# Query layer of a graph network: where the column sums over nodes without edges are made

## The diff under test

d1 no longer sums u and no longer stores TU (12 stores a block in place of 16, two steps fewer in the chain). The gathers of TU, the table UG, and l2's loading, turning, masking and summing of those rows are gone. Between l0 and l1 a 0/1 mask of the nodes without edges is made from MAP, turned on TensorE, and stored to UMD. In l2, each lane loads with every pair two blocks of u by rows from T3 (8 transfers, 256 bytes a row) and one slice of the mask; TensorE multiplies these rows, as weights, by two mask columns (16 matmuls a pair: 8 of u, 8 of u squared, each with its own 125x128 weights), ScalarE squares the rows in between and copies out four columns. These steps have a semaphore of their own, outside the lane's chain. ScalarE also makes the second of l2's two row copies out of PSUM, which VectorE made before. PACE has new lengths and lags for d1 and l2.

```diff
-    "d1": ((0, 37, 241, 278),
+    "d1": ((0, 34, 281, 315),
...
-    "l2": ((0, 182, 273, 364),
+    "l2": ((0, 144, 360, 426),
...
-        DTILE = [b[:, 512:1024] for b in BIG1]
+        UROWS = [(BIG1[l][:, 512:1024], BIG2[l][:, 0:512]) for l in range(L)]
+        MAPTILE = [b[0:MP, 0:W].bitcast(I32) for b in RW]
...
-                   *gate_steps, "u", "outT3", "us", "rows3", "uq")
+                   *gate_steps, "u", "outT3", "rows3")
...
-        P2 = Phase("l2", *edges, "tT", "cat", "own", "dT", "dm", "ds", "hold0", "dq", "hold1", "q", "qb", "kv", "qk", "vc", "logit", "lg",
+        P2 = Phase("l2", *edges, "tT", "cat", "own", "hold0", "hold1", "q", "qb", "kv", "qk", "vc", "logit", "lg",
...
@@ SyncE: d1
-                    store_rows_of(PD, l, rows_in_order(TU, node_at(b, half)), row_tile(ROWS[l], 2 * D)[:, half, :, 0:D])
...
-            run(PD, loadsD, "res1", ("rows1", stores1), ("uq", stores3))
+            run(PD, loadsD, "res1", ("rows1", stores1), ("rows3", stores3))
@@ SyncE: between l0 and l1
+            for k in range(4):
+                sp.wait_ge(map_moved[k], 16 * (NT // 4))
+            for k, b in enumerate(MAPTILE):
+                sp.dma_start(b, map_v[:, k * W:(k + 1) * W]).then_inc(pdma, 16)
             wait_phase_done(sp, P0)
+            sp.wait_ge(starts, 5)
+            sp.dma_start(UMD[:, :, :], UM[:, :, :]).then_inc(pdma, 16)
             first_credit(P1)
@@ SyncE: l2
-                load_rows(P2, l, DTILE[l][0:TE, :], UG[q, :, :])
                 loads12(P2, i, l, q, own_x2, SAME, FIRST, NEGP)
-                for half, hs in enumerate(HALF):
-                    load(P2, l, S[l][2][hs, :], mask_of(LAST, 64, q, half))
+
+            def u_rows(i, l):
+
+                sp.wait_ge(urow_steps[l], (i * UROW_STEPS) + UROWS_DONE)
+                sp.nop(nofuse=True)
+                q = pair(i, l)
+                sp.dma_start(UMQ[l][0:TE, :], UMD[:, bass.ds(q, 1), :].rearrange("p n c -> p (n c)")).then_inc(urows_in[l], 16)
+                for k, o in enumerate(UROWS[l]):
+                    rows = node_rows(T3, q * 2 + k)
+                    for ps in PARTS:
+                        for half in range(2):
+                            sp.dma_start(o[ps].rearrange("p (h j c) -> p h j c", h=2, j=J)[:, half],
+                                         rows[ps, half, :, 0:D]).then_inc(urows_in[l], 16)
+
+            def more_u(i, l):
+                if not isinstance(i, int) or i + 1 < P2.n(l):
+                    u_rows(i + 1, l)
...
+            for l in range(L):
+                sp.sem_inc(urow_steps[l], UROWS_DONE)
+                u_rows(0, l)
+            run(P2, loads2, "drn", ("den0", more_u), ("u", turned2), ("um", more2), ("rowsu", lambda i, l: store_rows(P2, T3, i, l, 2 * D)))
@@ GpSimd: l1
-                u_gather(n_)
-            u_store(NQ - 1)
@@ TensorE: between l0 and l1
+            for k in range(2 * J):
+                last = t.transpose(PA[k // J][0:TE, k % J * MP:(k % J + 1) * MP],
+                                   MX[k // 2][0:MP, k % 2 * TE:(k % 2 + 1) * TE], IDN[0:MP, 0:MP])
@@ TensorE: l2
+            def u_sums(P, i, l, place, bank_free, step, col):
+
+                if (yield P.place(place)):
+                    if not step:
+                        t.wait_ge(urows_in[l], i * (16 * 9) + 16 * 9)
+                    t.wait_ge(urow_steps[l], (i * UROW_STEPS) + (UROWS_DONE + step))
+                    after(P, i, l, bank_free, True)
+                    for c in range(2 * J):
+                        k, h, j = c // J, c // 2 % 2, c % 2 * 2
+                        m = (2 * h + k) * J + j
+                        last = mm(PB[l][:, W + col:W + col + 2], UROWS[l][k][0:TE, c % J * 128:(c % J + 1) * 128],
+                                  UMQ[l][0:TE, m:m + 2], c == 0, c == 2 * J - 1)
+                    last.then_inc(urow_steps[l], 1)
...
-                yield from pe(P, i, l, "own", lambda l: turn(PA[l], lambda j: DTILE[l][0:TE, j * 128:(j + 1) * 128]))
...
+                yield from u_sums(P, i, l, "mc0", "qk", 0, 0)
+                yield from u_sums(P, i, l, "dr", "qk", 3, 2)
 
                 def weights(l):
+                    t.wait_ge(urow_steps[l], (i * UROW_STEPS) + (UROWS_DONE + 5))
@@ ScalarE: d1
-                yield from sum_of(P, i, l, STATD, 0, MB, "u")
-                yield from sum_of(P, i, l, STATD, 1, MB, "us")
@@ ScalarE: l2
-                yield from sum_of(P, i, l, STATF, 0, Y, "dm")
-                yield from sum_of(P, i, l, STATF, 1, Y, "hold0")
...
+                if (yield P.place("mx0")):
+                    a.wait_ge(urow_steps[l], (i * UROW_STEPS) + (UROWS_DONE + 1))
+                    for o in UROWS[l]:
+                        a.activation(o[0:TE, :], o[0:TE, :], ACT.Square).then_inc(urow_steps[l], 1)
...
+                if (yield P.place("exp")):
+                    a.wait_ge(urow_steps[l], (i * UROW_STEPS) + (UROWS_DONE + 4))
+                    a.activation(STATU[:, :, bass.ds(pair(i, l), 1)], PB[l][:, W:W + 4], ACT.Copy).then_inc(urow_steps[l], 1)
...
                 yield from each(P, i, l, "outT", lambda l: xu_rows(l, 0), lambda l: turned_rows(PB[l]), ACT.Copy)
+                yield from each(P, i, l, "outT", lambda l: xu_rows(l, 1), lambda l: turned_rows(PA[l]), ACT.Copy)
@@ VectorE: between l0 and l1
+            d.wait_ge(pdma, 16 * 20)
+            for k, b in enumerate(MAPTILE):
+                last = b.rearrange("p (n k) -> p n k", k=2)[:, :, 0]
+                link(d.tensor_scalar(MX[k][0:MP, 0:W // 2], last, float(N), None, ALU.is_lt))
+            d.sem_inc(starts, 1)
+            d.wait_ge(ptr, 2 + 4 * J + 3)
+            for k in range(2):
+                for h in range(2):
+                    link(d.tensor_copy(UM[:, :, (2 * h + k) * J:(2 * h + k + 1) * J],
+                                       PA[k][0:TE, 0:J * MP].rearrange("p (j h n) -> p n j h", j=J, h=2)[:, :, :, h]))
+            d.sem_inc(starts, 1)
@@ VectorE: l2
-                    yield from tt(P, i, l, "dT", on(Y), on(PA), lambda l: S[l][2], ALU.mult)
...
-                if (yield P.place("outT")):
-                    d.wait_ge(P.store[l], i * (16 * P.stores) + 16 * P.stores)
-                    d.wait_ge(P.s[l], P.at(i, l, "outT"))
-                    d.tensor_copy(xu_rows(l, 1), turned_rows(PA[l])).then_inc(P.s[l], 1)
```

More of the change, by code:

```diff
@@ L112, in program @@
         XG, G3 = (nc.dram_tensor(n, (NQ, TE, 1024), F32).ap() for n in ("XG", "G3"))
-        UG = nc.dram_tensor("UG", (NQ, TE, 512), F32).ap()
         XE, UE = (nc.dram_tensor(n, (D, E), F32).ap() for n in ("XE", "UE"))
-        TU = nc.dram_tensor("TU", (N, D), F32).ap()
         MAP = nc.dram_tensor("MAP", (N, 2), I32).ap()
+        UMD = nc.dram_tensor("UMD", (TE, NQ, 4 * J), F32).ap()
         MASKS = nc.dram_tensor("MASKS", (6, E), F32).ap()
@@ L161, in program @@
         v = {n: VEC[:, k:k + 1] for k, n in enumerate(vec_names)}
-        STATD = sb("STATD", [128, 2, NB])
         STATE = sb("STATE", [128, 2, NQ])
-        STATF = sb("STATF", [128, 2, NQ])
+        STATU = sb("STATU", [128, 4, NQ])
+        UM = sb("UM", [TE, NQ, 4 * J])
+        UMQ = lanes("UMQ", 4 * J)
         SUMS = sb("SUMS", [128, 4])
@@ L169, in program @@
         ADD2 = MC[1][:, 0:128]
+        USUMS = MC[1][:, 128:130]
         ONES = BIG2[1][:, 128:256]
@@ L182, in program @@
         MAPBUF = [b[0:MP, 0:W].bitcast(I32) for b in WD]
-        URING = [sb(f"URING{k}", [TE, 512]) for k in range(2)]
-        DTILE = [b[:, 512:1024] for b in BIG1]
+        UROWS = [(BIG1[l][:, 512:1024], BIG2[l][:, 0:512]) for l in range(L)]
+        MAPTILE = [b[0:MP, 0:W].bitcast(I32) for b in RW]
         XIN1, UIN1 = ([b[:, c:c + W] for b in BIG1] for c in (0, 512))
@@ L198, in program @@
         pairs_in, pairs_out = ([sem(f"{n}{l}") for l in range(L)] for n in ("pairs_in", "pairs_out"))
-        u_in, u_out = ([sem(f"{n}{l}") for l in range(2)] for n in ("u_in", "u_out"))
+        urows_in, urow_steps = ([sem(f"{n}{l}") for l in range(L)] for n in ("urows_in", "urow_steps"))
         late_mask = [sem(f"late_mask{l}") for l in range(L)]
@@ L281, in program @@
         P4 = Phase("d3", *nodes, "lin", "lrelu", *ln_names(1), *ln_names(2), *out_steps)
-        for P_, n_ in ((P0, 2), (P1, 4), (P2, 2), (PD, 16), (P4, 4)):
+        for P_, n_ in ((P0, 2), (P1, 4), (P2, 2), (PD, 12), (P4, 4)):
             P_.stores, P_.credit = n_, n_
@@ L323, in program @@
         HALF = (slice(0, 64), slice(64, 128))
+        UROW_STEPS, UROWS_DONE = 5, 4
         def row_tile(buf, cols):
@@ L538, in _ @@
             first_credit(P2)
-            for k in range(2):
-                sp.wait_ge(u_out[k], 16 * (NQ // 2))
             def loads2(i, l):
                 q = pair(i, l)
-                load_rows(P2, l, DTILE[l][0:TE, :], UG[q, :, :])
                 loads12(P2, i, l, q, own_x2, SAME, FIRST, NEGP)
-                for half, hs in enumerate(HALF):
```

(37 more changed lines are left out.)

## The program it belongs to

```python
# _L2_gnn_ref, cut
q = (x @ Wq + bq).reshape(n, H, DH);  k = ...;  v = ...
logits = (q[dst] * ke).sum(-1) / jnp.sqrt(jnp.float32(DH))
m = jax.ops.segment_max(logits, dst, num_segments=n)
p = jnp.exp(logits - m[dst])
denom = jax.ops.segment_sum(p, dst, num_segments=n)
out = jax.ops.segment_sum(alpha[:, :, None] * ve, dst, num_segments=n)   # zero for a node without edges
x_r = x @ Wskip + bskip
g = jax.nn.sigmoid(jnp.concatenate([out, x_r, out - x_r], axis=-1) @ Wbeta)
out = g * x_r + (1.0 - g) * out
mean = out.mean(axis=0)      # over all nodes: needs the sums of out and of its square
var = out.var(axis=0)
out = (out - mean) * jax.lax.rsqrt(var + 1e-05) * gamma + beta_bn
return jnp.where(out >= 0, out, 0.01 * out)
```

## Baseline

| | |
|---|---|
| time, median of 3 runs | 6903.13 us (6897.47 to 6904.32) |
| the profiled execution's own time | 6902.53 us |
| its span | 6900.6 us |
| PE, PEld, DVE busy | 83%, 34%, 75% |
| ACT, POOL busy | 52%, 70% |
| hardware DMA queue, software DMA queue | 37.0%, 12.5% of 16 engines' span |

### Profiler output for the unedited kernel

One profiled execution on the slowest core, in us unless ns is written; L12 is line 12 of the kernel. 1 busy time (PEld: TensorE's weight loads), 2 busy tenths in 40 slices (PEclk: granted clock), 3 DMA queues, 4 the chain that ended last, 5 costly groups with the idle time before them and its releaser, 6 DMA issues.

```text
span 6900.6 us, 82809 instructions
## 1 busy us (share of the span) xinstructions
PE 5759.2 (83%) x14069; PEld 2356.0 (34%) x14069; DVE 5190.2 (75%) x7922; ACT 3583.4 (52%) x6256; POOL 4810.6 (70%) x3791
## 2 busy tenths in 40 slices
PE   4898998878967888888888887777777698878887
PEld 2444444434432222222222222333333244433333
DVE  3666666656758999999999995788888744458886
ACT  2888888875641222222222222344444387768886
POOL 4888888888878888888888810654444188877777
PEclk9999999989986677777777776777777799989999
DMA  2777777786542222222222211554544389975553
GB/s 62 188 185 187 184 189 187 186 145 118 118 92 44 50 47 49 49 49 48 49 50 48 49 26 25 135 131 131 136 127 129 87 212 215 217 171 113 111 120 71
DMA packets 983017, 780.86 MB, mean 113 GB/s; under 512 B 683389, under 2 KB 882567, under 8 KB 982844
## 3 DMA queue, kind: packets, MB, share of 16 engines
q1 hardware_dynamic: 791644, 611.76, 37.0%
q0 software_dynamic: 191200, 167.53, 12.5%
HBM read 417.82 MB, written 360.80 MB: 113 GB/s over the span
## 4 chain that ended last, share of the span: by engine, by line
PE 35%; DVE 25%; issue 15%; SPq 14%; ACT 7%; DMA 2%; DVEq 1%; POOL 1%; ACTq 0%; POOLq 0%
PE PA L841 21%; PE PB L841 12%; SPq L465 8%; DVE BIG L1338 5%; ACT SQ L1079 4%; DVE XD L1338 4%; SPq L450 3%; SPq L453 2%; DVE MX L1338 2%; DVE WD L1364 1%; DVE Y L1364 1%; DVE H L1364 1%; PE PA L926 1%; DMA UN<-MB 1%; DVE Y L1338 1%
## 5 line engine op out<-in xcount | busy, mean ns | idle before, releaser
L686 POOL DMA_INDIRECT TILE<-T,MAPV x800 | 1095.0, 1369 | 921.7 <-issue 527.4
L1079 ACT ACTIVATE SQ<-SQ 128x500 f32<-128x500 f32 (+2 forms) x1800 | 1091.8, 616 | 108.4 <-DVE SQ L1407 68.1
L1079 ACT ACTIVATE SQ<-PA,VEC 128x500 f32<-128x500 f32 x950 | 638.3, 672 | 705.5 <-PE PA L841 589.3
L841 PE MATMUL PA<-SQ,AVG 128*128 128x500 f32 x1200 | 693.1, 667 | 50.3 <-ACT SQ L1079 48.0
L702 POOL DMA_INDIRECT BIG<-T,MAPV x400 | 496.4, 1241 | 265.5 <-issue 265.5
L807 POOL DMA_INDIRECT out<-ROWS,SCATI x400 | 530.8, 1327 | 207.7 <-issue 119.7
L702 POOL DMA_INDIRECT BIG<-x,DSTI x400 | 506.3, 1266 | 188.3 <-issue 121.3
L702 POOL DMA_INDIRECT URING<-TU,DSTI x400 | 539.1, 1348 | 121.9 <-issue 119.2
L702 POOL DMA_INDIRECT MAPV<-MAP,SRCI x400 | 525.8, 1314 | 123.6 <-issue 121.3
L702 POOL DMA_INDIRECT BIG<-x,SRCI x400 | 506.0, 1265 | 121.9 <-issue 121.9
L733 POOL DMA_INDIRECT MAP<-MAPV,SCATI x400 | 504.2, 1261 | 122.0 <-issue 119.2
(11 more groups left out here) (279 smaller groups left out, 12012.4 us busy)
## 6 DMA issues: line engine op xcount, KB each, us to landing
T<-ROWS SPq DMA_DIRECT2D x150, 448.0 KB
MA<-MASKS SPq DMA_DIRECT2D x400, 125.0 KB
T<-ROWS SPq DMA_DIRECT2D x300, 112.0 KB
XD<-xT SPq DMA_DIRECT2D x200, 125.0 KB
XG<-BIG POOLq DMA_DIRECT2D x50, 500.0 KB
XN<-H SPq DMA_DIRECT2D x200, 125.0 KB
UN<-MB SPq DMA_DIRECT2D x200, 125.0 KB
MB<-MASKS SPq DMA_DIRECT2D x200, 125.0 KB
```

Of the source, the lines that this page charges most:

```text
L686: g.indirect_dma_start(tile[l][0:TE, c:c + cols], None, table, bass.IndirectOffsetOnAxis(index(q * J2 + h * J + j), 0)).then_inc(P.got[l], 16)
L841: return t.matmul(o, a, b, start=start, stop=stop)
L1079: a.activation(o(l), in_(l), f, **kw).then_inc(P.s[l], 1)
```

## Expected

The prediction saw d1 bound by waits through SyncE's store issues and the last store's landing, and PE becoming l2's limit. 6903 - 65 (d1) + 25 (mask, transfers) - 10 (l2) gave about 6853; predicted 6850 us, between 6740 and 6970.

## Measured

The edit cost 1.4% of the run time.

The changed kernel takes 6998.5 us (median of 3 runs, 6996.82 to 7001.6) against 6903.13 us. The ratio is 1.0141, 95% interval 1.0118 to 1.0164: about 95 us slower. The profiled execution has a span of 6999.9 us, 99.3 us more than before.

| stretch | before, us | after, us | difference |
|---|---|---|---|
| start to the first ScalarE instruction of l0 (d1) | 1566.4 | 1530.3 | -36.2 |
| from there to the last VectorE instruction of l0 | 450.1 | 447.5 | -2.6 |
| from there to l1's first edges on VectorE | 28.6 | 60.1 | +31.6 |
| l1, first to last VectorE instruction | 2245.2 | 2245.1 | -0.1 |
| from there to the first VectorE instruction of l2 | 25.1 | 49.5 | +24.4 |

What follows compares the result with a forecast made beforehand.

Steps and rivals of the forecast that it cites:

- Size of the sums: In l2, 16 float32 matmuls a pair take 5 to 6 us of PE against some 4.8 idle, making PE the limit.
- a partial rise and a gain of 0.2 us a pair: In l2, PE's clock rises in part with the denser work; a pair gains 0.2 us, about 10 us in all.
- The other side that the prediction named: In l2, the clock stays near 0.77 and PE bounds at 24.6 us a pair, 100 us more; about 6963 us; slower 0.30.
- The relief of the query layer: In l2, VectorE loses 1.36 us a pair (copy and masking), alone giving about 1.5 us a pair, 75 us in all.
- The dense pass: In d1, fewer store transfers, earlier stores and two fewer ScalarE passes take a block from 14.2 to 13.5 us, some 65 us.
- cap the gain "near that": Before l1, which waits for GpSimd's scatters, these cap d1's gain near 65 us.
- The 10 us for the mask between the layers: Between l0 and l1, making the mask costs about 10 us.
- The 15 us for 36 transfers ahead of the query layer's loads: At l2's start, 36 transfers issued ahead of its first loads cost about 15 us.
- No gain from GpSimd's relief in the attention layer: In l1, GpSimd is off the path, since VectorE kept its pace after the last gather; nothing comes from there.

## Review

### Why the prediction was wrong

The forecast was 6850 us, faster; measured were 6998.5 us. **The main cause is the sums on TensorE.** 16 float32 matmuls a pair, 32 instructions, each load a 125x128 block of rows as weights to multiply it by two columns: 4.5 us of TensorE a pair. With 12 of the 16 left out and nothing else changed the kernel took 6905.9 us, 93 us less. With all work on u out of the query layer it took 6845.2 us. The forecast's sum was 50 us less than before, the trace is 99 us more. Of these 149 us 94 lie in the course of the query layer, 9 in its later start, and 48 ahead of the attention layer, where most of the dense pass's gain did not arrive; the last two stages took 2 us less.

- **Size of the sums: nearly right, its effect wrong.** The step was: 5 to 6 us of TensorE a pair against some 4.8 idle, "PE becomes the limit unless its clock rises with the denser work", and then "a partial rise and a gain of 0.2 us a pair". This is the step that failed. The clock did not rise: 0.78 over 4400 to 5400 us of the query layer, 0.77 before, although TensorE went from 775 to 841 busy us; with four sums left it was 0.82, and with none 0.83 at 725 busy us. A pair took 24.46 us from first to last store of turned rows, 22.92 before: 75 us lost, where 10 were to be won. Nor could the idle time be filled. By an estimate from the busy time and the pace, TensorE was idle for 5.2 us a pair before and still for 3.9 us after, although the sums take only 4.5. The other side that the prediction named, 24.6 us a pair with the clock unmoved, has nearly the right pace but not the mechanism, since TensorE was not full: it was busy 84 of 100 us. Its total (6963 us) counted on the gain of the dense pass.
- **The relief of the query layer: real, two thirds of the size.** It was put down to VectorE, at 1.5 us a pair, 75 us. Without any work on u a pair took 21.95 us, 0.97 us less than before, 48 us in all. How much of that is VectorE's is not shown; the prediction left out that TensorE drops a turn of rows too, 0.7 us a pair. And the copy moved to ScalarE counts even beside the sums: put back on VectorE it cost 29 us (7027.6 us). The sum is then -48 us of relief and +123 us for work on u, of which 12 matmuls make 89; the remaining 34 lie in the other four matmuls, the waits for the squares (0.8 us a pair as the trace shows) and ScalarE's and SyncE's steps, which were not split up. The added row transfers are not among the causes: without them the kernel took 7011 us.
- **The dense pass: half the gain, and then swallowed.** 65 us were forecast from fewer stores and ScalarE passes: a block of 14.2 us was to take 13.5, with TensorE rising from 91 to 95 of 100 us busy. It took 13.57 us, near the forecast, but the start was mis-sized: before, it was 13.96 us from first to last store. The wait for the last store's landing did go (60.2 us in 1,000 before), but TensorE stayed at 91 of 100, its clock at 1.00 in place of 0.95, and the stage gained 36 us. What part the stores, the passes and the new order each have in them is not shown. The prediction said that GpSimd's scatters would cap the gain "near that" 65 us. That was the second mistake: the 8 gathers that open the attention layer come after all 400 scatters and 16 more gathers on GpSimd, and that chain ended only 7 us earlier. So of the 39 us that the dense pass and the edge layer behind it gained, 7 arrived. With half of the scatters left out the kernel took 6972.4 us, 26 us less. In the trace of before it could be read: the last scatter starts at 2001.4 us, the first of the 8 gathers at 2029.0, and VectorE waits 27.9 us for the attention layer's first rows.
- **The 10 us for the mask between the layers did not appear,** since the mask is ready at 2007.7 us and the rows that the attention layer waits for land at about 2036 us.
- **The 15 us for 36 transfers ahead of the query layer's loads were 24:** an issue of row transfers took 6.16 / 8 = 0.77 us. Behind the loads instead of ahead of them, the kernel took 6982.0 us, 16 us less.
- **No gain from GpSimd's relief in the attention layer: right.** The layer took 2245.2 us before and 2245.1 us after.

### What to carry to other kernels

Rows used as weights for one or two columns cost a whole weight load each, so a sum "outside the chain" is outside only in its semaphores: it takes its turn on the engine, and what stands behind it in that engine's program waits. Idle time of an engine between the steps of several lanes is not all free: here 5.2 us a pair were idle, the added sums took 4.5, and yet a pair got 1.5 us longer. And do not book a clock gain that no row shows. And a stage that gets shorter gives its time on only if every engine reaches the next stage earlier: look for the one that is still busy with older work.

### What the runs showed of the hardware that was not expected

The granted clock of the query layer followed neither TensorE's busy time nor the number of its instructions. In 1,000 us it was 0.78 at 841 busy us (2888 instructions), 0.82 at 741 (2093) with four sums and 0.83 at 725 (1806) with none, but 0.77 at 775 (1907) before the change, and in the old order of steps 0.72 at 669 (1458) without the work on u and 0.69 at 774 (2332) with it. Why is left open. A weight load of 128 float32 columns, with a matmul of two columns beside it, was seen at 116 ns with the clock at 1.00 and at 218 ns with it at 0.50, back to back, so short matmuls feel the clock through their loads.
